# Three fill steps of TensorE, 34 products of the 16-bit identity, taken out of a quantized gated layer

## The edit

TensorE's list loses its three fill steps. The order of all other steps is as it was, and no bank moves, since the fills took a bank of the spread step behind them and had none of their own. The list is wrapped anew, so most of its lines differ only in their breaks. Its two beginnings:

```diff
 PE_ORDER = steps_of("""
-    warm.0.13 turn_wmax.0.0 turn_wmax.0.1 turn_wmax.0.2 turn_wmax.0.3 turn_xmax.0.2 turn_xmax.0.3 turn_xmax.0.0
-    turn_xmax.0.1 turn_dmax.0.0 warm.1.13 spread_r.0 turn_wmax.1.0 turn_wmax.1.1 turn_wmax.1.2 turn_wmax.1.3
-    spread_s.0 turn_x.0.0 turn_xmax.1.2 turn_xmax.1.3 turn_xmax.1.0 turn_xmax.1.1 turn_dmax.0.1 turn_w.0.0 turn_cols
-    turn_w.0.1 spread_r.1 spread_ws.0 turn_x.0.1 up_mm.0.2 up_mm.0.3 spread_s.1 up_mm.0.0 up_mm.0.1 warm.2.8
-    turn_wmax.2.0 turn_wmax.2.1 turn_amax.0.0 turn_wmax.2.2 turn_wmax.2.3 turn_x.1.0 turn_x.1.1 turn_amax.0.1
...
+    turn_wmax.0.0 turn_wmax.0.1 turn_wmax.0.2 turn_wmax.0.3 turn_xmax.0.2 turn_xmax.0.3 turn_xmax.0.0 turn_xmax.0.1
+    turn_dmax.0.0 spread_r.0 turn_wmax.1.0 turn_wmax.1.1 turn_wmax.1.2 turn_wmax.1.3 spread_s.0 turn_x.0.0
+    turn_xmax.1.2 turn_xmax.1.3 turn_xmax.1.0 turn_xmax.1.1 turn_dmax.0.1 turn_w.0.0 turn_cols turn_w.0.1 spread_r.1
+    spread_ws.0 turn_x.0.1 up_mm.0.2 up_mm.0.3 spread_s.1 up_mm.0.0 up_mm.0.1 turn_wmax.2.0 turn_wmax.2.1
+    turn_amax.0.0 turn_wmax.2.2 turn_wmax.2.3 turn_x.1.0 turn_x.1.1 turn_amax.0.1 turn_xmax.2.2 turn_xmax.2.3
...
         for step in PE_ORDER:
-            if step[0] != "warm" and step[3:] in ((), (C - 1, 1)):
+            if step[3:] in ((), (C - 1, 1)):
                 seen[step[0]] = seen.get(step[0], 0) + 1
                 nth[step[:3]] = seen[step[0]]
...
-        warm_for, after = {}, None
-        for step in reversed(PE_ORDER):
-            if step[0].startswith("spread"):
-                after = step
-            elif step[0] == "warm":
-                warm_for[step] = after
-
         @block.tensor
         def _(pe):
             def bank_for(banks, step, free=None):
...
-            def warm(n, calls):
-                dst = bank_for(row, warm_for["warm", n, calls])
-                for _ in range(calls):
-                    pe.matmul(dst[:, :], IDENT16[:], IDENT16[:].unsqueeze(1).to_broadcast([P, 4, P]), start=True, stop=True)
-
...
-            steps = dict(warm=warm, turn_wmax=turn_wmax, turn_xmax=turn_xmax, turn_dmax=turn_dmax, turn_amax=turn_amax,
+            steps = dict(turn_wmax=turn_wmax, turn_xmax=turn_xmax, turn_dmax=turn_dmax, turn_amax=turn_amax,
```

More of the change, by code:

```diff
@@ L44 @@
[L44 to L68, removed]
@@ L69 @@
-    fold.2.0 gate.3.0.3.1 fold.2.1 gate.3.1.0.0 gate.3.1.1.0 sum.4 gate.3.1.2.0 gate.3.1.3.0 sumsq.4 wide.2.0 wide.2.1
+    turn_wmax.0.0 turn_wmax.0.1 turn_wmax.0.2 turn_wmax.0.3 turn_xmax.0.2 turn_xmax.0.3 turn_xmax.0.0 turn_xmax.0.1
+    turn_dmax.0.0 spread_r.0 turn_wmax.1.0 turn_wmax.1.1 turn_wmax.1.2 turn_wmax.1.3 spread_s.0 turn_x.0.0
+    turn_xmax.1.2 turn_xmax.1.3 turn_xmax.1.0 turn_xmax.1.1 turn_dmax.0.1 turn_w.0.0 turn_cols turn_w.0.1 spread_r.1
+    spread_ws.0 turn_x.0.1 up_mm.0.2 up_mm.0.3 spread_s.1 up_mm.0.0 up_mm.0.1 turn_wmax.2.0 turn_wmax.2.1
@@ new lines @@
+    turn_amax.0.0 turn_wmax.2.2 turn_wmax.2.3 turn_x.1.0 turn_x.1.1 turn_amax.0.1 turn_xmax.2.2 turn_xmax.2.3
+    turn_xmax.2.0 spread_ws.1 turn_dmax.1.0 turn_w.1.0 spread_sr2.0 turn_dmax.1.1 turn_xmax.2.1 turn_w.1.1 up_mm.1.2
+    up_mm.1.3 spread_r.2 up_mm.1.0 turn_wmax.3.0 turn_wmax.3.1 up_mm.1.1 turn_a.0 spread_s.2 spread_dws.0
+    turn_amax.1.0 turn_d.0 turn_wmax.3.2 down_mm.0.3 down_mm.0.2 turn_amax.1.1 turn_x.2.0 turn_wmax.3.3 down_mm.0.0
+    turn_xmax.3.2 turn_x.2.1 spread_sr2.1 down_mm.0.1 turn_dmax.2.0 turn_xmax.3.3 spread_ws.2 turn_w.2.0 turn_xmax.3.0
@@ new lines @@
+    spread_dws.1 turn_xmax.3.1 turn_w.2.1 turn_d.1 up_mm.2.2 up_mm.2.3 up_mm.2.0 turn_dmax.2.1 turn_a.1 turn_y.0.3
+    up_mm.2.1 turn_y.0.2 down_mm.1.3 down_mm.1.2 spread_r.3 spread_s.3 turn_amax.2.0 turn_y.0.0 turn_amax.2.1
+    turn_y.0.1 turn_dmax.3.0 down_mm.1.0 down_mm.1.1 gate.0.0.0.0 gate.0.0.1.0 gate.0.0.2.0 gate.0.0.3.0 gate.0.0.0.1
+    gate.0.0.1.1 gate.0.0.2.1 gate.0.0.3.1 gate.0.1.0.0 gate.0.1.1.0 gate.0.1.2.0 gate.0.1.3.0 gate.0.1.0.1
+    gate.0.1.1.1 gate.0.1.2.1 gate.0.1.3.1 gate.0.2.0.0 spread_sr2.2 gate.0.2.1.0 gate.0.2.2.0 gate.0.2.3.0
@@ new lines @@
+    gate.0.2.0.1 gate.0.2.1.1 gate.0.2.2.1 gate.0.2.3.1 gate.0.3.0.0 gate.0.3.1.0 gate.0.3.2.0 gate.0.3.3.0
+    spread_ws.3 turn_w.3.0 gate.0.3.0.1 turn_w.3.1 gate.0.3.1.1 turn_dmax.3.1 gate.0.3.2.1 turn_x.3.0 gate.0.3.3.1
+    spread_dws.2 turn_x.3.1 turn_d.2 up_mm.3.2 up_mm.3.3 up_mm.3.0 turn_y.1.3 turn_a.2 up_mm.3.1 turn_y.1.2
+    down_mm.2.3 turn_y.1.0 down_mm.2.2 turn_amax.3.0 turn_y.1.1 down_mm.2.0 down_mm.2.1 gate.1.0.0.0 gate.1.0.1.0
+    gate.1.0.2.0 gate.1.0.3.0 turn_amax.3.1 gate.1.0.0.1 gate.1.0.1.1 gate.1.0.2.1 gate.1.0.3.1 gate.1.1.0.0
@@ new lines @@
+    gate.1.1.1.0 gate.1.1.2.0 gate.1.1.3.0 turn_y.2.3 spread_sr2.3 gate.1.1.0.1 gate.1.1.1.1 gate.1.1.2.1 gate.1.1.3.1
+    gate.1.2.0.0 gate.1.2.1.0 gate.1.2.2.0 gate.1.2.3.0 gate.1.2.0.1 gate.1.2.1.1 turn_y.2.2 gate.1.2.2.1 gate.1.2.3.1
+    gate.1.3.0.0 gate.1.3.1.0 gate.1.3.2.0 gate.1.3.3.0 gate.1.3.0.1 gate.1.3.1.1 turn_a.3 gate.1.3.2.1 gate.1.3.3.1
+    turn_d.3 turn_y.2.0 spread_dws.3 turn_y.2.1 down_mm.3.3 down_mm.3.2 down_mm.3.0 gate.2.0.0.0 gate.2.0.1.0
+    down_mm.3.1 gate.2.0.2.0 gate.2.0.3.0 gate.2.0.0.1 gate.2.0.1.1 gate.2.0.2.1 gate.2.0.3.1 gate.2.1.0.0
@@ new lines @@
+    gate.2.1.1.0 gate.2.1.2.0 gate.2.1.3.0 gate.2.1.0.1 gate.2.1.1.1 turn_y.3.3 gate.2.1.2.1 gate.2.1.3.1 gate.2.2.0.0
+    gate.2.2.1.0 sum.1 gate.2.2.2.0 gate.2.2.3.0 gate.2.2.0.1 deep.0.0 deep.0.1 sumsq.1 fold.0.0 gate.2.2.1.1
+    gate.2.2.2.1 fold.0.1 gate.2.2.3.1 gate.2.3.0.0 turn_y.3.2 sum.2 turn_y.3.0 gate.2.3.1.0 gate.2.3.2.0 sumsq.2
+    wide.0.0 wide.0.1 turn_h.0.0 gate.2.3.3.0 turn_h.0.1 gate.2.3.0.1 gate.2.3.1.1 gate.2.3.2.1 gate.2.3.3.1
+    turn_y.3.1 deep.1.0 deep.1.1 fold.1.0 gate.3.0.0.0 fold.1.1 gate.3.0.1.0 gate.3.0.2.0 sum.3 wide.1.0 sumsq.3
@@ L70 @@
+    wide.1.1 turn_h.1.0 gate.3.0.3.0 turn_h.1.1 gate.3.0.0.1 gate.3.0.1.1 gate.3.0.2.1 deep.2.0 deep.2.1 fold.2.0
+    gate.3.0.3.1 fold.2.1 gate.3.1.0.0 gate.3.1.1.0 sum.4 gate.3.1.2.0 gate.3.1.3.0 sumsq.4 wide.2.0 wide.2.1
     turn_h.2.0 gate.3.1.0.1 turn_h.2.1 gate.3.1.1.1 gate.3.1.2.1 gate.3.1.3.1 deep.3.0 deep.3.1 fold.3.0 gate.3.2.0.0
```

## The program it belongs to

```python
def _smooth_quant_linear(x, w):           # x: [T, D], w: [O, D]
    amax_x = jnp.max(jnp.abs(x), axis=0)
    amax_w = jnp.max(jnp.abs(w), axis=0)
    s = jnp.sqrt(jnp.maximum(amax_x, EPS) / jnp.maximum(amax_w, EPS))
    s = jnp.maximum(s, EPS)
    xs = x / s
    ws = w * s
    x_scale = jnp.maximum(jnp.max(jnp.abs(xs), axis=-1, keepdims=True), EPS) / QMAX
    w_scale = jnp.maximum(jnp.max(jnp.abs(ws), axis=-1, keepdims=True), EPS) / QMAX
    x_q = jnp.clip(jnp.round(xs / x_scale), -QMAX, QMAX)
    w_q = jnp.clip(jnp.round(ws / w_scale), -QMAX, QMAX)
    return x_q @ w_q.T * x_scale * w_scale.T

def _expert_forward(xe, guw, dw):         # for each of 4 batches
    h = _smooth_quant_linear(xe, guw)     # [512, 512] by [512, 512]
    gate, up = jnp.split(h, 2, axis=-1)
    a = jax.nn.silu(gate) * up
    return _smooth_quant_linear(a, dw)    # [512, 256] by [512, 256]
...
# _L0_ffn_ref: layer norm, a "thought" from the last token that goes through
# 4 steps of norm, d1 (512x2048), gelu, d2 (2048x512), then
gate = jax.nn.sigmoid(x @ gate_w + gate_b)
out = x + gate * broadcast
return layer_norm(out, out_gamma, out_beta)
...
x = x + jnp.tanh(g_xattn[0]) * _L0_xattn_ref(_layernorm(x), fside_BxS2xS2_0, ctx_1024)
x = x + jnp.tanh(g_ffn[0]) * _L0_ffn_ref(_layernorm(x), ...)
```

## Where the time went without the edit

| | us |
|---|---|
| median of 3 runs | 241.87 (241.38 to 243.7) |
| the profiled execution | 241.85 |
| its span | 239.6 |
| mean granted TensorE clock | 0.963 |
| PE busy | 199.2 (83%) |
| DVE busy | 174.7 (73%) |
| ACT busy | 146.7 (61%) |
| POOL busy | 139.7 (58%) |

### Profiler output for the unedited kernel

How to read it: one execution, slowest core, us unless ns; L and a number is a source line. 1 busy time by engine, 2 the same in 40 slices (tenths; PEclk the granted TensorE clock), 3 DMA queues, 4 the chain that set the end, 5 groups by cost and what they waited for, 6 DMA issues and landing times.

```text
span 239.6 us, 4702 instructions
## 1 busy us (share of the span) xinstructions
PE 199.2 (83%) x1671; PEld 149.5 (62%) x1679; DVE 174.7 (73%) x411; ACT 146.7 (61%) x276; POOL 139.7 (58%) x135
## 2 busy tenths in 40 slices
PE   6793678685765689999999999999999999999700
PEld 2452563563544458887688877866666655799700
DVE  3789999999999999999996774344412030699990
ACT  2372999998799995379918924273111221899730
POOL 2215419929989938999587975296101010049992
PEclk9999599999999999999999999999999999999955
DMA  6899996004020200001980044000000000000688
GB/s 191 315 381 392 419 424 250 1 10 168 0 93 0 75 15 0 0 3 46 347 311 2 11 165 178 0 3 0 4 3 0 3 0 3 0 3 1 204 238 259
DMA packets 12453, 27.05 MB, mean 113 GB/s; under 512 B 992, under 2 KB 3088, under 8 KB 11536
## 3 DMA queue, kind: packets, MB, share of 16 engines
q1 hardware_dynamic: 11856, 26.24, 31.1%
q10 hardware_dynamic: 576, 0.53, 0.6%
HBM read 22.57 MB, written 4.19 MB: 112 GB/s over the span
## 4 chain that ended last, share of the span: by engine, by line
PE 45%; DVE 14%; issue 13%; ACT 12%; POOL 8%; DMA 3%; SPq 1%; POOLq 1%; DVEq 0%; ACTq 0%
PE bank L1252 20%; PE bank L1276 5%; PE bank L1225 5%; PE bank L1303 5%; PE bank L1143 4%; POOL X L558 4%; DVE TOP L859 4%; DVE MX L803 3%; DMA W<-in_fside_BxS2xS_dram 3%; ACT XN L602 2%; ACT WQ L629 2%; POOL RSTDO L476 2%; ACT XQ L629 2%; PE bank L1203 2%; DVE ST L776 2%
## 5 line engine op out<-in xcount | busy, mean ns | idle before, releaser
L1252 PE MATMUL bank<-YT,GATE 128*128 128x256 f32 x256 | 61.6, 381 | 0.0
L1252 PEld LDWEIGHTS bank<-YT,GATE 128*128 128x128 f32 x256 | 46.0, 190 | 5.6 <-issue 0.5
L803 DVE TENSOR_REDUCE MX<-bank 128x4 f32<-128x512 f32 x48 | 31.5, 683 | 1.1 <-PE bank L1143 0.9
L476 POOL TENSOR_TENSOR RSB<-VAR,NHALF 128x4 f32<-128x4 f32 x5 | 5.1, 1012 | 33.2 <-DVE VAR L1005 33.2
L494 POOL TENSOR_TENSOR W<-W,S_ROW 128x512 f32<-128x512 f32 x16 | 21.1, 1348 | 4.2 <-ACT S_ROW L607 4.2
L517 POOL TENSOR_TENSOR X<-X,Z 128x512 f32<-128x512 f32 x16 | 20.8, 1323 | 2.3 <-DVE Z L950 2.3
L533 POOL TENSOR_TENSOR X<-X,BET_ROW 128x512 f32<-128x512 f32 x16 | 21.9, 1400 | 0.0
L776 DVE BATCH_NORM_STATS2 ST<-X 128x6 f32<-128x512 f32 x26 | 16.6, 681 | 5.2 <-DMA X<-in_x_dram 3.6
L476 POOL TENSOR_TENSOR S<-RT,HALF 128x4 f32<-128x4 f32 (+1 forms) x8 | 7.8, 970 | 19.2 <-DVE RT L830 19.2
L1225 PE MATMUL bank<-WQT,XQT 128*128 128x512 bf16 x60 | 14.6, 379 | 4.0 <-DVE MX L803 1.6
L981 DVE TENSOR_REDUCE FOLD<-bank 128x20 f32<-128x80 f32 x6 | 1.5, 242 | 21.8 <-PE bank L1312 21.8
(11 more groups left out here) (181 smaller groups left out, 501.2 us busy)
## 6 DMA issues: line engine op xcount, KB each, us to landing
D<-in_L_ffn_d_w_dram SPq DMA_DIRECT2D x2, 4096.0 KB, 19.3
out_dram<-X SPq DMA_DIRECT2D x16, 256.0 KB, 3.7
X<-in_x_dram SPq DMA_DIRECT2D x3, 1024.0 KB, 11.5
W<-in_fside_BxS2xS_dram SPq DMA_DIRECT2D x3, 1024.0 KB, 10.2
DW<-in_ctx_dram SPq DMA_DIRECT2D x4, 512.0 KB, 6.0
W<-in_fside_BxS2xS_dram SPq DMA_DIRECT2D x4, 256.0 KB, 7.4
GATE<-in_L_ffn_gate_w_dram SPq DMA_DIRECT2D x1, 1024.0 KB, 8.3
AGG<-in_L_ffn_agg_w_dram SPq DMA_DIRECT2D x1, 1024.0 KB, 5.0
```

The source lines that it names most:

```text
L476: pool.tensor_tensor(dst, src, exponent, ALU.pow).then_inc(done, 1)
L803: dve.tensor_reduce(dst, ps[acc.bank[(kind,) + at_]][:, :].rearrange("p (c q) -> p c q", q=P), AX.X, ALU.max, apply_absolute_value=True).t ...
L1252: ins = pe.matmul(ps[acc.bank["gate", b, m]][:, half], GATE[:, c, m * P:(m + 1) * P], YT[b][:, c, half], start=(c == 0), stop=(c == C - 1) ...
```

## A guess before measuring

In the first 45 us VectorE and ScalarE were taken to set the pace, with TensorE feeding them. Fills as queued work saved 0 to 0.1 us; the slow start carried about 1.1 us: 241.9 + 1.1 = 243.0 us, range 241.4 to 245.3.

## On the chip

Run time went up by 0.78%.

| | before | after |
|---|---|---|
| median, us | 241.87 (241.31 to 243.7, 19 runs) | 243.67 (242.5 to 245.66, 19 runs) |
| ratio | | 1.0078, 95% interval 1.006 to 1.0095 |
| profiled execution, us | 241.85 | 242.99 |
| its span, us | 239.6 | 241.2 |
| its mean granted clock | 0.963 | 0.950 |

The kernel is slower by 0.8%. The other three engines do the same work in the same busy time. The profiled execution of after is one of the quicker ones: 242.99 us against a median of 243.67, and a span of 241.2 us against a median of 241.8 for the spans of the 19. Its trace shows a span that is 1.6 us longer than before's. The two device times differ by only 1.14 us, since the time outside the span differs between executions too (2.25 us in before's profiled one, 1.79 in after's).

What follows compares the result with a forecast made beforehand.

Steps and rivals of the forecast that it cites:

- the fills cost nothing as queued work: At the three fills, the steps behind wait for weights, VectorE's R or W's DMA anyway; removing them saves 0 to 0.1 us.
- the slow start: Without the first fill, about 4 us of slow work from 8.3 us; banks before the first smoothing factor end 0.8 to 1.6 us later.
- the clock holds without the second and third fill: Idle stretches of some 3 and 2.4 us, expected to be survived; the clock stayed full at 1.87 us of work in 4.
- The named way to end slower: Clock drops in an idle stretch or never rises before 20 us: another 2 us, about 245.3; over 1% slower: 0.25.

## Looking back

### Why the prediction was right in its time and wrong in one step

The prediction was 243.0 us, 241.4 to 245.3, with no change beyond 1% as the likeliest; measured were 243.67 us, 0.78% over before.

**The main cause.** The fills, 34 products that nobody reads, act through TensorE's clock, and through nothing else that was found. Without them TensorE works at its low speed at places where the next engine waits for it. In the profiled execution of the changed kernel 0.59 us went at the start, by 16 slow transposes in 3.89 us (1.97 us in the kernel before, for the same work at full speed, 17 us into it), and 1.0 us more near 57 us, where eight matrix products took 3.56 us in a stretch with a granted clock of 0.57. Before, they ran at full clock (the seven that the trace holds took 1.67 us), and the next step that ScalarE waits for, the spread of R (the reciprocal of the smoothing factors) to all partitions, came 2.18 us earlier; 0.6 of that is the late start. What shows it from the other side: with the three fills in place and 45 more such products in TensorE's gaps up to 60 us, the clock stayed full in the profiled execution, TensorE was busy 9 us longer, and the kernel took 241.34 us, with eight of ten executions within 0.1 us of each other, where before scattered from 241.31 to 243.06 beside it.

**Right: the fills cost nothing as queued work.** The prediction said that the step behind the second fill waits for VectorE's R in any case and the one behind the third for a DMA. After the change the weight loads of the spread of R waited 3.40 us for R, and the first transposes of the third batch's W waited 1.47 us for their DMA. Those transposes started 0.17 us earlier than before (41.73 against 41.90 us), with their DMA, and two steps later the gain was gone: the next transposes of W waited for VectorE and started at 44.64 us, against 44.05.

**Right in kind, too large in size: the slow start.** It foresaw about 4 us of slow transposes and 0.8 to 1.6 us of delay at the first smoothing factor. Measured: 3.89 us slow and 0.59 us of delay in the changed kernel, below that range. Its sum held the slow banks against VectorE's reductions alone. But before, TensorE had waited for W's DMA between its first banks (0.79 us ahead of the second, 0.24 and 0.32 us ahead of the next two), and part of the slow work takes the place of that waiting. With the first fill alone taken out five banks came slow and the delay was 1.13 us; with the first two out it was 1.08 us. The delay was carried on in full, as was said: 0.57 of the 0.59 us were left at the second batch's first quantization, at 44 us.

How long the slow start lasts differs from execution to execution. The Trainium skill, "TensorE: Matmul & The Clock Gate", part 1 (the HAM clock gate), says that "the default state is throttled, and activity releases the throttle", and that the count of slow products changes between executions of one kernel. The traces agree: of the four kernels without the first fill, whose lists begin with the same work, two have four slow banks in their profile and two have five.

**Wrong: that the clock holds without the second and third fill.** The prediction asked only whether the clock outlives the two gaps that these fills had covered, of some 3 and 2.4 us. In the changed kernel it did: they became 3.17 and 1.47 us long, with the granted clock at 1.00. It fell 15 us behind the later one, at 56 us, where the prediction took a window of before, 1.87 us of work in 4 at full clock, for a sign that it would stay full. That window was partly the luck of one execution: of 63 further executions of before only 32 have a span as short as the profiled one's (239.7 us or less). With the second fill alone out, the stretch from 52 to 56 us was busy to 1.96 us, the start was on time, and the clock fell at 56 us: the next eight products of X and W took 3.09 us, the first gate product was 1.0 us late, and the kernel took 242.83 us, 0.38% over before, with no execution among eleven as short as before's best. With the third alone out the same 1.96 us met no fall in the profiled execution; the median was 242.26 us, 0.23% over, and half of the executions were as short as before's best. The step should have been a chance, not a yes. Of the six kernels that had fills missing and nothing put in their place, five had a fall after 34 us in their profile, and their stretch up to the gates was 0.75 to 1.06 us longer.

**The named way to end slower was real, but only in part.** The prediction's strongest way to end slower was a fall of the clock ahead of 20 us that slows the spread of S and the W path, for about 2 us more. With the second and third fill out it happened: a fall at 16.5 us and the spread S on ScalarE at 21.27 instead of 20.02 us. Of these 1.25 us, 0.64 were left at the second batch's smoothing factors, not 2: VectorE waited only 0.92 us for W and had other work before. In the changed kernel itself the clock held there.

**The sum.** Predicted were 1.1 us of loss for the start and none else. Measured in the profiled execution were 0.6 for the start and 1.0 for the clock's fall in the middle; the median of 19 executions lost 1.8. The time came out inside the range, and near 243.0, because a term that was put too high and one that was left out met: that is luck, not the mechanism.

**What stays open.** The slowest executions of the changed kernel, 245.12 to 245.66 us, have a mean granted clock of 0.935 or 0.936, those at 243 to 244.3 us one of 0.942 to 0.950, and the fastest, 242.5 us, 0.958. So the time goes with the clock there as well, but none of the slowest has a profile, and at which steps their further 2 us go was not seen. Before has a few such executions too (243.75 to 244.09 us at a clock of 0.936). Open is also how the second fill, at 14 us, acts on a fall at 56 us, and whether the third is worth anything by itself. Feeding only the gaps from 44 to 59 us, with the first two fills out, gave 243.24 us (242.18 to 244.97); its profile has no fall there and its median span is 1.0 us shorter than without the feeding (240.7 against 241.7 us), but the device times don't set the two apart (243.52 us without).

### What to carry to other kernels

Products that nobody reads can carry their weight in a stage where TensorE is not the bottleneck: price them by the clock of the steps behind them that another engine waits for, not by their own busy time. One profile at full clock doesn't show that the clock is safe: look at how the executions scatter, since a kernel whose clock sometimes falls has a tail in its times (before: to 243.06 us beside it) that a fully fed one has not (242.06 us at most). The fed kernel's gain is this tail: its best executions are no faster than before's. Where TensorE is half busy, feed all of its gaps ahead of the critical steps: the first fill alone kept the start fast, but the clock fell at three further places behind it. Where feeding starts from a kernel that scatters, compare the spread and not only the medians.

### What the runs showed of the hardware

The clock fell without any long rest of TensorE. From 42 us on, ahead of the fall at 56 us in the changed kernel, its longest idle stretch was 1.22 us, with 2.46 us of work in the 4 us from 52 on. Nor does equal work give an equal clock: 1.96 us of work in the same 4 us went with a fall in one execution and with none in another.

A low clock was at times free: before ran at 0.50 from 24 to 30 us, and the kernel that kept it full there reached its first gate product only 0.02 us earlier (93.53 against 93.55).

The granted clock of the profile can't be trusted for the first microseconds. It reads 1.00 from 8 to 12 us in the changed kernel, whose weight loads in that stretch stand below it, and below them those of the kernel before at 27 us, where it was granted 0.50:

```profile
8.00:12.00 4.00, 3.77 (x17) 3.42 (x18) 2.71 (x10) 2.08 (x4) 1.22 (x2) 1.00 1.08 397
...
9.30 2.42 PEld L1134 LDWEIGHTS bank<-IDENT,W 128*128 128x128 f32 x12 [0.38 <-DMA W<-in_fside_BxS2xS_dram]
```

```profile
27.17 3.28 PEld L1143 LDWEIGHTS bank<-IDENT,XN 128*128 128x128 f32 x16 [1.36 <-ACT XN L602]
```

A weight load takes 0.20 us in the first of these lines and 0.21 in the second, where the clock is low by the profile as well; in the fast banks of before four took 0.42 us, 0.105 each. At the start the durations of the instructions tell the speed, not the clock's row.
